# Carrying destinations and weights with the rows of two expert layers, and weaving a route chain with shared rows

## The chip, the cores and the metric

One core of a Trainium2 chip runs the whole program; the other cores are idle. The metric is the device time of one execution in microseconds (us), lower is better. TensorE (PE) multiplies matrices, VectorE (DVE) and ScalarE (ACT) work on tiles, GpSimd (POOL) does small arithmetic and issues the indirect DMAs, SyncE (SP) issues the plain ones. The engines run their own instruction streams and meet at semaphores.

## The reference, cut to what matters

2048 tokens (16 blocks of 128 rows) of width 256 go through two decoder layers: attention, a convolution or a cross attention, and a mixture of experts, each followed by a layer norm. The change touches the two mixtures only.

```python
# layer 0: 8 experts, the best 2 of each token; rows and weights quantised in blocks of 32
scores = sigmoid(xf @ gate_w.T); _, sel = top_k(scores + expert_bias, 2)
top_scores = top_scores / (sum(top_scores) + 1e-20)
routed = xf[order // 2] * ts_sorted[:, None]          # weighted before the expert
h = silu(h1) * h3; routed_out = mxfp8_qdq(h) @ mxfp8_qdq(w2[e]).T
y0 = silu(xf @ sw1.T) * (xf @ sw3.T) @ sw2.T + routed_sum
# layer 1: 16 experts, the best 4 of each token
topk_w, topk_idx = top_k(softmax(x @ gate_w.T), 4); topk_w = topk_w / topk_w.sum(-1)
shared = silu_mul(x @ shared_gate_up.T, 704) @ shared_down.T * sigmoid(x @ shared_gate_vec.T)
y1 = shared + sum_e silu_mul(x @ w_gu[e].T, 176) @ w_d[e].T * cw[:, e]   # weighted after the expert
x = layernorm(x + y)
```

## The kernel before, in words

Both mixtures sort tokens by expert. A routing chain on DVE (class `Sorted`: `mark`, on PE `rank`, then `place`, `experts`) finds for every (token, choice) a slot in a table of expert tiles of 128 rows. POOL scatters the rows to that table in DRAM (`xbuf`), SP loads it tile by tile, PE and the others compute the expert, the result goes to `ybuf` in DRAM, and comes back to its token. A shared expert, computed for each block ("row" r) of 128 tokens, fills the time around it: the first `FIRST` rows before the expert tiles, the others after them. Engines run lists in program order; the order around the change is written out by hand.

**Layer 0, `sparse_mx_stage`.** DVE quantises the rows in pairs of blocks (`quantise`, 8 of them) beside shared rows 0 to 7; POOL issues 4 scatters a pair (L1325). Ten groups of 4 tiles follow: SP loads (L989), PE transposes (L1045) and multiplies (L1053), ACT applies silu, DVE multiplies (L1258) and quantises (L869 to L885, L1271), POOL subtracts in the middle of that (L1332), PE transposes and multiplies (L1072), ACT evicts into `mx_ysb` (L1157), SP stores contiguously (L992). Behind the groups POOL gathers each token's two results by its slots, one indirect DMA per block and choice (L1340, 32 in all, 4 blocks deep), woven with the powers for the layer norm (L1349). DVE walks shared rows 8 to 15 and, beside them, computes one eighth of the rotary angles per row (`angles(r - FIRST)`, L1186 to L1196, tiles `sin_t` and `cos_t`), and adds, sums up and normalises two blocks a row (`combine`, `normalise`, L1280, L154 to L157, L1286).

**Layer 1, `sparse_moe_stage`.** PE transposes all rows and computes logits. DVE then runs the whole route chain; only behind it stands the first `shared_hidden`, the product that frees a half of PE's double buffer `ps_h`:

```python
order.mark(nc, ch.link, g["iota"], idxf).then_inc(mask_ready, 1)
...
order.place(nc, ch.link, ps_rank, ps_count).then_inc(slots_ready, 1)
order.experts(nc, ch.link, g["number"]).then_inc(map_ready, 1)
ch.end()
```

so that PE does two of the up projections of row 0 (L1948), then `ranks()`, and waits. From `slots_ready` on POOL issues 64 scatters (L2240) of rows that carry one more number: the place in `ybuf` where the result belongs. 79 expert tiles follow 10 shared rows. For tile k SP loads `m_xs` (L1901, two buffers) after

```python
sp.wait_ge(xT_done, k - 1)
sp.wait_ge(place_ready, k - 1)
```

PE transposes it (L1986), multiplies (L2002), ACT applies silu, DVE multiplies (L2169) and turns the carried number into an index (L2172), PE transposes (L1994) and multiplies (L2011), DVE evicts (L2178), POOL scatters the result (L2250). Behind the tiles SP loads the results, now in token order, block by block (L1904), while PE does shared rows 10 to 15. DVE adds them with their weight, `weighted(i, k)` (L2192: for a pair i of blocks and choice k, two instructions of 256 columns), one pair a shared row, three steps late (`LAG`), and the layer norm of a pair follows (`statistics`). What is left of the 32 steps runs after PE's last row.

Of the kernel before, what the change touches and what calls it, by code (L numbers as in the profile page):

```python
# [6 lines left out]
F32 = mybir.dt.float32  # L7
BF16 = mybir.dt.bfloat16
I32 = mybir.dt.int32
U32 = mybir.dt.uint32  # L10
# [163 lines left out]
class Sorted:  # L174
# [22 lines left out]
    def mark(self, nc, link, iota, idxf):  # L197

        E, K, four = self.E, self.K, [P, self.K, NB, self.E]
        link(nc.vector.tensor_tensor(self.oh[:], iota[:, 0:E].unsqueeze(1).unsqueeze(1).to_broadcast(four),  # L200
                                     idxf[:, :, 0:K].rearrange("p b k -> p k b").unsqueeze(3).to_broadcast(four), ALU.is_equal))
        with nc.allow_low_precision(reason="the sums are 0 or 1"):
            link(nc.vector.tensor_reduce(self.mask[:, 4:4 + NB, :], self.oh.rearrange("p k b e -> p b e k"), AX.X, ALU.add))  # L203
        link(nc.vector.tensor_tensor(self.win2[:], self.mask[:, 1:4 + NB, :], self.mask[:, 0:3 + NB, :], ALU.add))
        return nc.vector.tensor_tensor(self.win4[:], self.win2[:, 2:3 + NB, :], self.win2[:, 0:1 + NB, :], ALU.add)
# [10 lines left out]
    def place(self, nc, link, ps_rank, ps_count):  # L216
# [5 lines left out]
        for i, d in enumerate(self.steps):  # L222
# [3 lines left out]
                                            ALU.mult, ALU.add))  # L226
        link(nc.vector.tensor_tensor(self.slots.rearrange("p k b e -> p k (b e)"), self.oh.rearrange("p k b e -> p k (b e)"),
# [663 lines left out]
def sparse_mx_stage(nc, g, w, th, q, w13q, w2q, pos_dram, cos_t, sin_t, zeroed, xbuf, ybuf, ahead):  # L891
# [9 lines left out]
    FIRST, DEPTH = 8, 4  # L901
# [3 lines left out]
    with ExitStack() as ctx:  # L905
# [12 lines left out]
        xq = sb("xq", [P, NB, K, D], BF16)  # L918
# [7 lines left out]
            ("xs", [P, T, D]), ("xeT", [P, T, KC, P]), ("hq", [P, T, F]), ("hqT", [P, T, F // P, P])))  # L926
# [5 lines left out]
        got = [sb(f"got{i}", [P, K, D]) for i in range(DEPTH)]  # L932
# [16 lines left out]
            sem("up_done"), sem("ssilu"), sem("sh_ready"), sem("sT_done"), sem("sT_in"), sem("sy_done"), sem("acc_ready"))  # L949
        xs_in, y_stored = [sem(f"xs_in{u}") for u in range(2)], [sem(f"y_stored{u}") for u in range(2)]  # L950
# [23 lines left out]
        with nc.Block() as block:  # L974
            @block.sync
            def _(sp):
                w.fetch(sp)
                sp.dma_start(pos[:], pos_dram).then_inc(angles_in, 16)
# [5 lines left out]
                def period(j, u, has):  # L984
                    k = 2 * j + u
                    if has(0):
                        if not isinstance(k, int) or k >= 2:
                            sp.wait_ge(xe_done, k - 1)
                        sp.dma_start(xs[u][:], xbuf[bass.ds(k * T * P, T * P), :].rearrange("(t p) d -> p t d", p=P)).then_inc(xs_in[u], 16)  # L989
                    if has(-3):  # L990
                        sp.wait_ge(y_in, 2 * (k - 2))
                        sp.dma_start(ybuf[bass.ds((k - 3) * T * P, T * P), :].rearrange("(t p) d -> p t d", p=P),  # L992
                                     ysb[1 - u][:]).then_inc(y_stored[1 - u], 16)

                groups(period, sp, 0, 3)
# [108 lines left out]
            def _(act):  # L1104
# [31 lines left out]
                def period(j, u, has):  # L1136
# [11 lines left out]
                    if has(-1):  # L1148
# [4 lines left out]
                        for i in range(2):  # L1153
                            act.wait_ge(y_done, 2 * (k - 1) + i + 1)
                            if i == 0 and has(-3):
                                act.wait_ge(y_stored[1 - u], 16 * (j + (u - 1) // 2))
# [18 lines left out]
            def _(dve):  # L1175
# [51 lines left out]
                def quantise(i):  # L1227
                    v, m = (a.rearrange("p r k (n j) -> p (r k n) j", j=MXBL) for a in (xv[i % 2], xm))
                    q = xq[:, QROWS * i:QROWS * i + QROWS].rearrange("p r k (n j) -> p (r k n) j", j=MXBL)
# [6 lines left out]
                    mx_clip(nc, cx.link, q, v, xmost[:, :]).then_inc(xq_ready, 1)  # L1236
# [39 lines left out]
                def combine(b):  # L1276
                    dve.wait_ge(acc_ready, b + 1)
                    dve.wait_ge(got_in[b % DEPTH], 16 * K * (b // DEPTH + 1))
# [39 lines left out]
            def _(pool):  # L1318
                pool.wait_ge(slots_ready, 1)
                pool.wait_ge(zeroed.sem, zeroed.total)  # L1320
                for b in range(NB):
# [6 lines left out]
                def period(j, u, has):  # L1328
                    k = 2 * j + u
                    if has(0):  # L1330
                        pool.wait_ge(hm_ready, k + 1)
                        nc.gpsimd.tensor_tensor(hv[u][:], hv[u][:], hm[u][:], ALU.subtract).then_inc(hr_ready, 1)  # L1332

                groups(period, pool, 0, 0)

                def gather(b):
                    if b >= DEPTH:
                        pool.wait_ge(sums, K * (b - DEPTH + 1))
                    for k in range(K):
                        nc.gpsimd.indirect_dma_start(got[b % DEPTH][:, k, :], None, ybuf,  # L1340
                                                     bass.IndirectOffsetOnAxis(ap=slot_u[:, k, b:b + 1], axis=0)).then_inc(got_in[b % DEPTH], 16)

                for u in range(2):
                    pool.wait_ge(y_stored[u], 16 * (G // 2))
                for b in range(DEPTH):
                    gather(b)
                for b in range(NB):
                    pool.wait_ge(ve_ready, b + 1)
                    nc.gpsimd.tensor_tensor(rstd[:, b:b + 1], ve[:, b:b + 1], g["mhalf"][:, 0:1], ALU.pow).then_inc(rstd_ready, 1)  # L1349
                    if b + DEPTH < NB:  # L1350
                        gather(b + DEPTH)
# [458 lines left out]
XW = D + 1  # L1810
# [3 lines left out]
def sparse_moe_stage(nc, g, w_sh, w_ex, marks_dram, zeroed, xbuf, ybuf, out):  # L1814
# [7 lines left out]
    FIRST = 10  # L1822
    QROWS, NPAIR = 2, NB // 2
    DEPTH, NYB, LAG = 10, 4, 3
# [593 lines left out]
```

## Time and profile before

| | us |
|---|---|
| median of 3 runs | 2020.06 (2018.81 to 2023.79) |
| the profiled execution, its own time | 2011.0 |
| its span, first to last instruction | 2009.2 |
| PE busy | 1641.1 (82%) |
| DVE busy | 1185.8 (59%) |
| ACT busy | 897.5 (45%) |
| POOL busy | 690.8 (34%) |

The profile is of one execution; its times run from the first instruction. Layer 0's mixture lies at about 409 to 680 us, layer 1's at 1599 to the end. Shares over the whole span average stages with different limits. A granted clock of 1.0 is TensorE at 2.4 GHz, 0.5 is 1.2 GHz.

### The profile page before, as it was taken

Reading aid. Unit: us, or ns where it says so; the run is one execution under the profiler, and the core shown is the slowest. Engines: PE = TensorE matmul, PEld = TensorE weight load, DVE = VectorE, ACT = ScalarE, POOL = GpSimd, SP = SyncE. Lnnn points to the kernel's source line nnn. Section 1 sums busy time; section 2 is a strip of 40 time slices with the busy share of each in tenths; the row PEclk is TensorE's granted clock in tenths of the full one; section 3 lists DMA queues with packets and bytes.
Section 4 is the critical chain, followed back from the end, with each engine's and each line's share of the span. In section 5 each row is a group of like instructions: output and inputs, shape, how many; then the busy total and the mean of one; then the engine's idle time right before and its main releaser. Section 6 shows DMA issues by size and latency. Waiting matters only on the chain. (4 is left out here: it accounts for less than half of the span.)

```text
span 2009.2 us, 29801 instructions
## 1 busy us (share of the span) xinstructions
PE 1641.1 (82%) x8274; PEld 1084.2 (54%) x8294; DVE 1185.8 (59%) x2835; ACT 897.5 (45%) x2842; POOL 690.8 (34%) x685
## 2 busy tenths in 40 slices
PE   4877779754456488878999999999999779999995
PEld 3555544432233266645666666666666556676663
DVE  2888748679796545545666666666666342233246
ACT  3665520041341278745555555555555312333334
POOL 0333247214226400124344444344434037333321
PEclk9888889676777699988999999999999869999998
DMA  3111720010122100200000000000010152233352
GB/s 106 40 43 39 273 89 0 0 48 27 58 84 74 40 11 13 104 25 6 8 6 8 5 5 5 8 5 8 5 50 0 58 155 103 92 103 98 97 188 78
DMA packets 59949, 108.74 MB, mean 54 GB/s; under 512 B 8971, under 2 KB 44587, under 8 KB 59147
## 3 DMA queue, kind: packets, MB, share of 16 engines
q1 hardware_dynamic: 49443, 81.42, 12.1%
q0 software_dynamic: 9424, 25.08, 3.7%
q10 hardware_dynamic: 1008, 1.31, 0.2%
q8 instruction: 39, 0.64, 0.1%
q14 instruction: 35, 0.29, 0.0%
HBM read 60.10 MB, written 41.39 MB: 51 GB/s over the span
## 5 line engine op out<-in xcount | busy, mean ns | idle before, releaser
L1594 ACT ACTIVATE x_prob<-x_s,x_nb,x_rs 128x256 f32<-128x256 f32 x256 | 142.5, 562 | 183.5 <-DVE x_nb L1703 183.2
L510 ACT ACTIVATE a_prob<-a_ps_s,a_nmax 128x128 f32<-128x128 f32 x512 | 181.0, 400 | 17.1 <-DVE a_nmax L601 17.0
L1761 POOL TENSOR_TENSOR xT<-x_own,x_other 128x512 f32<-128x512 f32 x64 | 81.0, 1266 | 161.2 <-DVE x_other L1646 136.1
L1504 PE MATMUL x_s<-x_kT,x_qT 128*128 128x256 f32 x512 | 134.3, 386 | 0.0
L1522 PE MATMUL x_o<-x_pT,x_v 128*128 128x512 f32 x256 | 123.5, 605 | 6.3 <-ACT x_pT L1602 6.3
L1453 PE MATMUL x_F<-w_x_wq,x_xT 128*128 128x512 f32 x256 | 121.9, 599 | 7.2 <-ACT x_kT L1585 7.2
L2250 POOL DMA_INDIRECT moe_out<-m_ysb,m_place_u x79 | 75.7, 959 | 142.8 <-DVE m_ysb L2178 134.4
L510 ACT ACTIVATION_READ_ACCUMULATOR a_prob<-a_ps_s,a_nmax 128x1 f32 x512 | 122.8, 240 | 0.0
L1530 PE MATMUL x_p<-w_x_wo,xT 128*128 128x256 f32 x512 | 113.1, 379 | 0.0
L2002 PE MATMUL m_bank<-w_ex_gu,m_xTt 128*128 x316 | 108.6, 467 | 0.3 <-ACT m_xTt L2103 0.3
L2169 DVE TENSOR_TENSOR m_h<-m_bank,m_sl 128x176 f32<-128x176 f32 x79 | 27.0, 342 | 135.8 <-ACT m_sl L2113 135.8
L1530 PEld LDWEIGHTS x_p<-w_x_wo,xT 128*128 128x128 f32 x512 | 96.1, 190 | 12.9 <-issue 0.5
L1948 PE MATMUL m_bank<-mxq,xT 128*128 128x352 f32 x256 | 91.5, 486 | 9.7 <-DVE m_hs L2155 9.2
L1707 DVE RECIPROCAL x_rsum<-x_sums 128x2 f32<-128x2 f32 x128 | 21.3, 166 | 129.2 <-ACT x_prob L1594 129.2
L1504 PEld LDWEIGHTS x_s<-x_kT,x_qT 128*128 128x128 f32 x512 | 90.5, 194 | 7.9
L1701 DVE TENSOR_REDUCE x_mx<-x_s 128x2 f32<-128x512 f32 x128 | 87.6, 684 | 11.2 <-PE x_s L1504 7.4
L1711 DVE TENSOR_SCALAR x_prob<-x_prob,x_rsum 128x256 f32<-128x256 f32 x256 | 90.2, 394 | 4.5
L1515 PEld LDWEIGHTS x_p<-ident,x_prob 128*128 128x128 f32 x512 | 62.3, 142 | 47.8 <-issue 42.2
L2011 PE MATMUL m_bank<-w_ex_down,m_hT 88*128 x316 | 81.3, 379 | 0.5 <-ACT m_hT L2108 0.5
L1515 PE MATMUL x_p<-ident,x_prob 128*128 128x128 f32 x512 | 78.0, 275 | 4.2 <-DVE x_prob L1711 4.2
L695 POOL TENSOR_TENSOR a_rstd<-a_ve,mhalf 128x1 f32<-128x1 f32 x32 | 17.6, 549 | 181.1 <-DVE a_ve L157 181.1
L1602 ACT COPY x_pT<-x_p 128x512 f32<-128x512 f32 x128 | 75.8, 592 | 7.4 <-PE x_p L1515 7.0
(324 smaller groups left out, 4018.6 us busy)
## 6 DMA issues: line engine op xcount, KB each, us to landing
moe_in<-zero SPq DMA_DIRECT2D x20, 514.0 KB, 15.9
m_xs<-moe_in SPq DMA_DIRECT2D x79, 128.5 KB, 2.1
w_ex_gu<-moe_out SPq DMA_DIRECT2D x16, 512.0 KB, 7.4
a_wv<-in_L_ffn_mxw SPq DMA_DIRECT2D x12, 512.0 KB, 3.6
w_ex_gu<-in_L_ffn_expert_gu SPq DMA_DIRECT2D x1, 5632.0 KB
mx_out<-mx_ysb SPq DMA_DIRECT2D x10, 512.0 KB, 3.2
a_xs<-XA SPq DMA_DIRECT2D x32, 128.0 KB, 3.0
w_ex_down<-in_L_ffn_expert_down SPq DMA_DIRECT2D x1, 2816.0 KB
```

Source lines behind the costliest of these rows:

```text
L510: m = nc.scalar.activation(prob[:, h, :], ps_s[:, bank, at, :], ACT.Exp, bias=nmax[:, bank, at:at + 1], accum_out=sums[u][:, h:h + 1])
L1453: m = nc.tensor.matmul(F[bank].rearrange("p r d -> p (r d)"), x[:, kc, :], w[:, kc, :], start=kc == 0, stop=kc == KC - 1)
L1504: m = nc.tensor.matmul(ps_s[i % 2][:, e, :], qT[u][:, h // REP, h % REP, :], kT[u][:, h // REP].rearrange("p t s -> p (t s)"), start=True, ...
L1515: m = nc.tensor.transpose(ps_p[:, kt, e, :], prob[i % 2][:, e, kt * P:(kt + 1) * P], ident[:])
L1522: m = nc.tensor.matmul(ps_o.rearrange("p r d -> p (r d)"), v[u][:, kt, j * HD:(j + 1) * HD], pT[j % 2][:, kt].rearrange("p r s -> p (r s)" ...
L1530: m = nc.tensor.matmul(ps_y, oT[:, h, :], wo[:, h, :], start=h == 0, stop=h == H - 1)
L1594: m = nc.scalar.activation(prob[i % 2][:, e, :], ps_s[i % 2][:, e, :], ACT.Exp, bias=nb[:, h:h + 1], scale=rs[u][:, h:h + 1], accum_out=su ...
L1701: nc.vector.tensor_reduce(mx[:, hs], ps_s[i % 2][:], AX.X, ALU.max).then_inc(S["max_ready"], 1)
L1711: m = nc.vector.tensor_scalar(prob[i % 2][:, e, :], prob[i % 2][:, e, :], rsum[:, h:h + 1], None, ALU.mult)
L1948: m = nc.tensor.matmul(ps_h[e % 2], xT[:, r, kc, :], wsg[:, kc, e, :], start=kc == 0, stop=kc == KC - 1)
L2002: m = nc.tensor.matmul(ps_h[u], xTt[u][:, kc, :], weg[:, kc, bass.ds(e, 1), :].rearrange("p a f -> p (a f)"), start=kc == 0, stop=kc == KC ...
L2011: m = nc.tensor.matmul(ps_y[u], hT[u][:, i, :], wed[:, bass.ds(e, 1), i, :].rearrange("p a d -> p (a d)"), start=i == 0, stop=i == 1)
```

## The change

Layer 0: a row scattered to the table carries its destination in `ybuf` as well (two more bfloat16 columns that hold one float32). DVE turns the four numbers of a tile's rows into indices at the start of each group. Instead of SP storing a group, POOL scatters its four tiles, behind the subtraction of the next group; instead of 32 gathers, SP loads 16 blocks in token order, 8 deep, into the group's buffers. The first five angle steps (`GAP`) move ahead of the groups; the other three stay beside shared rows 8 to 10.

Layer 1: six `shared_hidden` are placed inside the route chain, two more right behind it, `experts` goes behind row 2, `ranks()` behind the first up projection of row 1. 13 shared rows stand ahead of the tiles and 3 behind. A row carries its weight too, which DVE applies with the product of the expert's hidden row, so that the last additions are plain ones of 512 columns. `m_xs` gets four buffers, freed by the hidden row of four tiles earlier. The results are loaded for two blocks at a time, 5 pairs deep.

```diff
@@ sparse_mx_stage
-    FIRST, DEPTH = 8, 4
+    FIRST, DEPTH, GAP = 8, 8, 5
-                    if has(-3):
-                        sp.wait_ge(y_in, 2 * (k - 2))
-                        sp.dma_start(ybuf[...], ysb[1 - u][:]).then_inc(y_stored[1 - u], 16)
+                def values(b):
+                    sp.dma_start(got[b % DEPTH][:], ybuf[MXSPARE + b * P * K:MXSPARE + (b + 1) * P * K, :]...)
@@ DVE, start of period(j, u)
                     if has(0):
+                        dve.wait_ge(marks_in, 16)
+                        dve.wait_ge(xs_in[u], 16 * j + 16)
+                        nc.vector.tensor_tensor(place_u[:, bass.ds(k * T, T)].unsqueeze(2), xs[u][:, :, D:MXW].bitcast(F32),
+                                                spare[:, bass.ds(k * T, T)].unsqueeze(2), ALU.max).then_inc(place_ready, 1)
@@ DVE, around the groups
                 dve.wait_ge(xq_ready, NPAIR)
+                for i in range(GAP):
+                    angles(i)
                 groups(period, dve, 0, 1)
...
-                    angles(r - FIRST)
+                    if r - FIRST + GAP < 8:
+                        angles(r - FIRST + GAP)
@@ POOL
-                groups(period, pool, 0, 0)
+                for k in range(G + 1):
+                    if k < G:
                         pool.wait_ge(hm_ready, k + 1)
+                        nc.gpsimd.tensor_tensor(hv[k % 2][:], hv[k % 2][:], hm[k % 2][:], ALU.subtract).then_inc(hr_ready, 1)
+                    if k:
+                        pool.wait_ge(place_ready, k)
+                        for t in range(T):
+                            if t % 2 == 0:
+                                pool.wait_ge(y_in, 2 * (k - 1) + t // 2 + 1)
+                            n = T * (k - 1) + t
+                            nc.gpsimd.indirect_dma_start(ybuf, ...place_u[:, n:n + 1]..., ysb[1 - k % 2][:, t, :], None)
-                    for k in range(K):
-                        nc.gpsimd.indirect_dma_start(got[b % DEPTH][:, k, :], None, ybuf, ...slot_u[:, k, b:b + 1]...)
@@ sparse_moe_stage
-    FIRST = 10
+    FIRST = 13
-    DEPTH, NYB, LAG = 10, 4, 3
+    DEPTH, NYB, LAG = 5, 4, 3
@@ SP
-                    if not isinstance(k, int) or k >= 2:
-                        sp.wait_ge(xT_done, k - 1)
-                        sp.wait_ge(place_ready, k - 1)
+                    if not isinstance(k, int) or k >= NYB:
+                        sp.wait_ge(h_ready, k - NYB + 1)
@@ PE
-                    if r == 0 and e == 1:
+                    if r == 1 and e == 0:
                         ranks()
@@ DVE
                 ch.link(m)                                   # the maxima
+                shared_hidden(0, 0)
...
                 ch.link(nc.vector.tensor_copy(idxf[:], idx[:]))
+                shared_hidden(0, 1)
+                order.mark(..., between=lambda i: shared_hidden(0, 2 + i)).then_inc(mask_ready, 1)
...
+                shared_hidden(1, 0)
                 dve.wait_ge(rank_done, 1)
+                order.place(..., between=lambda i: shared_hidden(1, 1)).then_inc(slots_ready, 1)
+                shared_hidden(1, 2)
+                shared_hidden(1, 3)
-                        nc.vector.tensor_tensor(h[u][:], ps_h[u][:, FI:2 * FI], sl[u][:], ALU.mult).then_inc(h_ready, 1)
+                        nc.vector.scalar_tensor_tensor(h[u][:], ps_h[u][:, FI:2 * FI], xs[v][:, D + 1:XW], sl[u][:], ALU.mult,
+                                                       ALU.mult).then_inc(h_ready, 1)
-                        nc.vector.scalar_tensor_tensor(acc[:, b, :], got[b % DEPTH][:, k, :], wk[:, b, k:k + 1], acc[:, b, :],
-                                                       ALU.mult, ALU.add).then_inc(sums[u], 1)
+                    nc.vector.tensor_tensor(both, both, got[i % DEPTH][:, :, k, :], ALU.add).then_inc(sums, 1)
```

## Rows read from the trace of the kernel before

**Rows 1.** Windows: stretch, its length, busy us (count) by engine, granted clock, DMA.

```profile
506.50:516.70 10.20, 2.17 (x11) 1.44 (x13) 0.00 (x0) 1.40 (x2) 1.73 (x2) 0.50 0.32 96
516.70:612.00 95.30, 51.44 (x305) 29.61 (x308) 85.47 (x130) 44.59 (x77) 23.52 (x10) 0.77 0.22 70
623.00:680.20 57.20, 26.64 (x54) 12.72 (x52) 47.06 (x115) 7.89 (x13) 45.83 (x45) 0.66 0.23 69
1619.30:1639.60 20.30, 6.06 (x20) 3.38 (x19) 18.09 (x79) 2.40 (x5) 2.73 (x3) 0.58 0.50 106
1726.40:1936.50 210.10, 203.08 (x944) 146.73 (x944) 65.65 (x235) 75.77 (x236) 74.61 (x78) 0.99 0.32 97
```

**Rows 2.** Waits of DVE, 615.3 to 680.2 us: total, times, longest.

```profile
DVE XA L1286 <- POOL mx_rstd L1349: 5.2, 8, 1.9
DVE xT L1280 <- DMA mx_got<-mx_out,mx_slot_u: 3.4, 2, 2.7
```

**Rows 3.** Timeline of layer 0: start, duration, instruction, idle before it.

```profile
507.58 0.96 POOL L1325 DMA_INDIRECT mx_in<-mx_xq,mx_slot_u  x1 [0.30 <-issue]
...
568.30 2.35 POOL L1332 TENSOR_TENSOR mx_hv<-mx_hv,mx_hm 128x1024 f32<-128x1024 f32 x1 [6.38 <-DVE mx_hv L1271]
...
623.02 0.89 DVE L1280 TENSOR_TENSOR xT<-xT,mx_got 128x256 f32<-128x256 f32 x2 [2.74 <-DMA mx_got<-mx_out,mx_slot_u]
...
630.06 1.45 DVE L1190 TENSOR_SCALAR cos_t<-cos_t 128x2048 f32<-128x2048 f32 x1
...
637.03 2.28 DVE L1192 SCALAR_TENSOR_TENSOR sin_t<-cos_t,sin_t 128x2048 f32<-128x2048 f32 x1
...
637.74 2.38 POOL L1340 DMA_INDIRECT mx_got<-mx_out,mx_slot_u  x1 [0.30 <-issue]
```

**Rows 4.** Waits of PE in layer 1's route chain, 1619.3 to 1639.6 us.

```profile
PE m_bank L1948 <- DVE m_hs L2155: 8.3, 1, 8.3
PE m_bank L209 <- DVE m_win L205: 5.9, 1, 5.9
```

**Rows 5.** Chain that ended last: start, duration, piece; route chain, shared rows, tiles.

```profile
1637.61 1.47 DVE m_expf L237
...
1652.87 1.38 PE m_bank L1948 x4
...
1661.25 1.38 PE m_bank L1948 x4
...
1735.24 1.19 PE m_bank L2002 x4
...
1745.35 1.19 PE m_bank L2002 x4
...
1811.19 3.69 DMA m_xs<-moe_in
```

**Rows 6.** Timeline of SP, where the first tile loads are issued.

```profile
1721.68 8.53 SPq L1901 DMA_DIRECT2D m_xs<-moe_in  x4
```

**Rows 7.** Waits of PE in the tile stretch, 1726.4 to 1936.5 us.

```profile
PE m_bank L1986 <- DMA m_xs<-moe_in: 6.0, 5, 1.5
```

**Rows 8.** Groups of DVE by line and shape: count, busy us, mean ns, idle before.

```profile
L1642 DVE TENSOR_TENSOR x_own<-x_F,x_tabs 128x512 f32<-128x512 f32 x96 | 65.2, 679 | 0.0
...
L2160 DVE SCALAR_TENSOR_TENSOR xT<-m_bank,m_sig,XA 128x256 f32<-128x256 f32 x16 | 7.7, 481 | 7.2 <-PE m_bank L1965 7.2
L2169 DVE TENSOR_TENSOR m_h<-m_bank,m_sl 128x176 f32<-128x176 f32 x79 | 27.0, 342 | 135.8 <-ACT m_sl L2113 135.8
L2172 DVE TENSOR_TENSOR m_place_u<-m_xs,m_marks 128x1 f32 x68 | 10.4, 153 | 0.0
```

**Rows 9.** Timeline of DVE at the end: two pairs of blocks.

```profile
1989.69 3.26 DVE L2192 SCALAR_TENSOR_TENSOR xT<-w_ex_gu,m_wk,xT 128x256 f32<-128x256 f32 x8
1994.92 0.48 DVE L2160 SCALAR_TENSOR_TENSOR xT<-m_bank,m_sig,XA 128x256 f32<-128x256 f32 x1
...
1995.44 3.26 DVE L2192 SCALAR_TENSOR_TENSOR xT<-w_ex_gu,m_wk,xT 128x256 f32<-128x256 f32 x8
```

More of the change, by code:

```diff
@@ L931, in sparse_mx_stage @@
         hleast, hmost = ([sb(f"{n}{u}", [P, NX]) for u in range(2)] for n in ("hleast", "hmost"))
[L932 removed]
+        got = [a[:, K * i:K * (i + 1), :] for a in hv + hm for i in range(T // K)]
         stats, mv, ve, rstd = sb("stats", [P, 6]), sb("mv", [P, NB, 2]), sb("ve", [P, NB]), sb("rstd", [P, NB])
@@ L985, in period @@
                     k = 2 * j + u
[L986 to L995 removed]
+                    if not isinstance(k, int) or k >= 2:
+                        sp.wait_ge(xe_done, k - 1)
+                        sp.wait_ge(place_ready, k - 1)
+                    sp.dma_start(xs[u][:], xbuf[bass.ds(k * T * P, T * P), :].rearrange("(t p) d -> p t d", p=P)).then_inc(xs_in[u], 16)
+                def values(b):
+                    sp.dma_start(got[b % DEPTH][:], ybuf[MXSPARE + b * P * K:MXSPARE + (b + 1) * P * K, :].rearrange(
+                        "(p k) d -> p k d", k=K)).then_inc(got_in[b % DEPTH], 16)
+                groups(period, sp, 0, 0)
+                for u in range(2):
+                    sp.wait_ge(y_stored[u], 16 * T * (G // 2))
+                for b in range(NB):
+                    if b >= DEPTH:
+                        sp.wait_ge(sums, K * (b - DEPTH + 1))
+                    values(b)
             @block.tensor
@@ L1844, in sparse_moe_stage @@
         room = Room(weg.rearrange("p c e f -> p (c e f)"))
-        got = [room.take([P, RK, D]) for i in range(DEPTH)]
+        got = [room.take([P, 2 * RK, D]).rearrange("p (r k) d -> p r k d", r=2) for i in range(DEPTH)]
         stats, mv, ve, rstd = sb("stats", [P, 2, 6]), sb("mv", [P, NB, 2]), sb("ve", [P, NB]), sb("rstd", [P, NB])
@@ L1867, in sparse_moe_stage @@
         got_in = [sem(f"got_in{i}") for i in range(DEPTH)]
-        sums = [sem(f"sums{u}") for u in range(2)]
+        sums = sem("sums")
         shift, minus, shifted = sb("shift", [P, NB]), sb("minus", [P, NB]), sem("shifted")
@@ L1913, in _ @@
                     sp.wait_ge(y_stored[i], 16 * ((TILES + NYB - 1 - i) // NYB))
-                for b in range(NB):
-                    if b >= DEPTH:
-                        sp.wait_ge(sums[b % 2], RK * ((b - DEPTH) // 2 + 1))
-                    values(b)
+                for i in range(NPAIR):
+                    if i >= DEPTH:
+                        sp.wait_ge(sums, RK * (i - DEPTH + 1))
+                    values(i)
                 for b in range(NB):
@@ L2197, in statistics @@
                         b = 2 * i + u
-                        dve.wait_ge(sums[u], RK * (i + 1))
+                        dve.wait_ge(sums, RK * (i + 1))
                         layer_norm_stats(nc, cb.link, acc[:, b, :], stats[:, u, :], mv[:, b, :], ve[:, b:b + 1], fence).then_inc(ve_ready, 1)
-                for r in range(FIRST):
+                accumulate(0)
+                for r in range(2, FIRST):
                     for e in range(SE):
                         shared_hidden(r, e)
-                    if r:
-                        accumulate(r - 1)
+                    accumulate(r - 1)
+                    if r == 2:
+                        order.experts(nc, ch.link, g["number"]).then_inc(map_ready, 1)
+                        ch.end()
                 accumulate(FIRST - 1)
```

140 lines of the change are left out of this document (72 added, 68 removed).

## The prediction, made before the changed kernel was built

> **What bounds the kernel now.** I read the page for where the two mixtures lie, then windows over their stages, the waits inside them, the chain that ended last, and the timeline where two engines meet. No engine bounds the whole; each stage has its own limit.
>
> Layer 0, ahead of the groups: DVE has nothing at all to do for 10.2 us, while the last scatters leave and the first tiles come in (506.5 to 516.7) [rows 1]. In the groups DVE is busy 85.5 of 95.3 us, POOL only 23.5 [rows 1]; one group takes 2.35 + 6.38 = 8.73 us, as POOL's subtraction and its wait show [rows 3]. Behind the groups, from the first addition at 623.02 to 680.2, DVE is busy 47.1 of 57.2 us and PE 26.6 [rows 1, 3]: DVE sets the pace there, with waits for POOL's powers (5.2 us, queued behind gathers) and for gathered data (3.4, of which 2.7 ahead of the first addition) [rows 2].
>
> Layer 1: during the route chain PE works 6.1 of 20.3 us at a clock of 0.58 [rows 1] and waits 5.9 + 8.3 = 14.2 us for DVE [rows 4]. Then a shared row takes 1661.25 - 1652.87 = 8.38 us, PE-bound [rows 5]. In the tiles PE is busy 203.1 of 210.1 us [rows 1]; four tiles take 10.11, so 2.53 each [rows 5], and 79 of them 199.7: 10.4 us are lost, 6.0 of them in five waits for a tile load [rows 7], whose landing then shows in the chain itself, as the 3.69 us [rows 5]. At the very end DVE alone works off pairs of blocks [rows 9].
>
> **The change, layer 0.** *(a) Angles into the gap.* Each long step takes 2.28, each step of one input 1.45 or less [rows 3]; the five that move (long, short, short, long, long) are at most 2.28 x 3 + 1.45 x 2 = 9.7 us and fit into 10.2. They are not free: POOL's last scatter starts at 507.58 and needs 0.96, but an indirect DMA issued 0.71 us into a long step needed 2.38: it finished 0.81 after that step ended (637.03 + 2.28 = 639.31; 637.74 + 2.38 = 640.12) [rows 3]. So the last scatter waits for the first long step and perhaps for the two short ones: between 0 (both engines pass freely) and 9.7 us (it waits out all five). I take 2.6, a long step's rest and part of a short one: **+2.6**.
>
> The Trainium skill (SBUF — State Buffer, Who interferes with whom) says that DVE in a two-port mode, or with two SBUF inputs against a GpSimd instruction that reads SBUF, makes the later of the two wait for the whole instruction of the other. The 2.38 agrees in kind; by the rule taken literally the scatter waits for at least the one step it meets.
>
> *(b) An index step per group.* Like L2172, 0.153 [rows 8], on the engine that bounds the groups, ten times: **+1.5** (0 if it hides in the change from one instruction to the next). Its wait for `xs_in` costs nothing while tiles are loaded a group ahead; without that cover a load would add its landing. DVE's product of the group queues behind it, and PE behind that.
>
> *(c) POOL's four scatters per group.* 4 x (0.96 + 0.30) = 5.0 beside the subtraction's 2.35: 7.4 of 8.73, so they fit into the 6.38 [rows 3]: 0. Named cover gone, see the rival. SP loses ten stores: nothing waits for SP there.
>
> *(d) Values by SP instead of POOL gathers.* The last group's four scatters replace one store and the first gathers on the way to the first addition; the fourth meets an angle step. I put it 0.7 later: **+0.7** (-1 to +3).
>
> *(e) Behind the groups.* Angle steps 2 to 7 ran after 623.02: 1.45 + 3 x 2.28 + 1.45 + 2.28 = 12.0; only step 7 (2.28) stays behind the first addition, the two others run in the wait ahead of it: -9.7. The waits for POOL (-5.2) and the second wait for data (-0.7) go [rows 2]. What is late next is PE: 26.6 us of work at a clock of 0.66 in a stretch of 41.6 still fits, but in chains of product, transposes, eviction and down projection; I give back 1.2 (0 to 4): **-14.4**.
>
> Layer 0 sums to 2.6 + 1.5 + 0.7 - 14.4 = **-9.6**.
>
> **Layer 1.** *(f) Weave.* The products inside the chain let PE do up projections 3 to 6 in its wait: at 1.38 [rows 5] over the clock of 0.58 [rows 1] 2.4 each, 9.5 in all; the chain grows by the products ahead of the ranks, four at 0.34 [rows 8] partly overlapped, 1.1. Bounds 0 and the 14.2 of waiting [rows 4]: **-8.4**. `experts` (two steps of 1.47 and a short one [rows 5]) leaves the chain and lands between rows 2 and 3, where the next product queues behind it; bounds 0 and 3.1, I take **+0.7**.
>
> *(g) Three rows ahead.* **+25.1** (3 x 8.38) there. Row 2 would start at 1644.5, the last row's downs 11 pitches later, at 1736.7; before they started at 1652.87 + 8 x 8.38 = 1719.9, beside the first tile load at 1721.68 [rows 5, 6]. The scatters move later by what the chain grows (six products, one wait, perhaps 3 us), so the tiles lie ready about 12 us early. Were that cover gone, PE would wait for them.
>
> *(h) Tiles.* Loads now leave four tiles ahead, so the 6.0 of waits go [rows 7], with what the pipeline needs to fill after each, and the wait for the first load. Bounds 6.0 and 10.4; I take **-8.5**. The product with a weight column costs more: L2160's form has 481 for 256 columns, L2169 342 for 176; with the slope between 342 and L1642's 679 for 512 (1.0 per column) that is 481 - 80 = 401, or 0.06 more [rows 8]. It lies beside PE's down projection of the tile before; exposed it would cost 79 x 0.06 = 4.7. I take 0.
>
> *(i) The end.* Three rows of four steps, 12 steps or three pairs, lose their cover. Before: 21 of 32 steps ran beside PE's rows, 11 after; now 9 and 23. An open pair took 1995.44 - 1989.69 - 0.52 for the shared row's addition between = 5.23 [rows 9]; four plain additions of 512 at 0.68 [rows 8] + 0.04 replace the 3.26: 4.85. So -25.1 + 3 x 4.85 - 2.75 x 0.38 = **-11.5**. An addition might take 0.55 to 0.8 (512 columns at 1.0 ns, or two of the eight instructions of 0.41): that is +-3.
>
> Layer 1 sums to -8.4 + 0.7 + 25.1 - 8.5 - 11.5 = **-2.6**. Together -12.2: the profiled execution's 2011.0 becomes 1998.8, its span of 2009.2 about 1997. The median of the runs, 2020.06, stands 9.1 above the profiled execution; I carry the difference over: **2007.8 us**.
>
> **Rivals.** A change within 0.3%, 6 us, can hardly be told from none here; 2014.0 is that line.
>
> *Angles starve the last scatter (chance 0.13).* It waits out all five steps, 9.7 instead of 2.6: 2007.8 + 7.1 = 2014.9. For it: the 2.38 [rows 3]. Against: POOL was queued first and steps have ends.
>
> *The weave weaves nothing (0.10).* PE stays at the low clock, each product waits for its projection, the ranks come as late as PE gains: 8.4 lost, 2016.2. For it: the clock of 0.58 [rows 1]. Against: DVE has work for 18 of 20 us in which PE can run.
>
> *POOL becomes the bound of the groups (0.07), the other side.* If each issue takes 2.38 instead of 0.96 because DVE's long instructions surround it, POOL needs 2.35 + 4 x 2.68 = 13.1 a group, 4.3 over 8.73; nine groups, 39 us: 2047. It decides for slower once a group passes 8.73 + (12.2 + 6)/9 = 10.8, an issue of 1.8. For it: a group's DVE is 90% busy [rows 1]. Against: the scatter at 507.58 follows its predecessor at the plain step [rows 3], though DVE was idle by then. The Trainium skill's rule above (SBUF — State Buffer, Who interferes with whom), applied to every issue, is this rival.
>
> *More than I count (0.15).* PE's clock rises with the weave and behind the groups, all of 14.2 and of 10.4 is won: -5.8 - 1.9, and 1.2 of (e): 1998.9.
>
> *As worked out (0.55),* 2002 to 2013 by the bounds of its own terms.
>
> **How the numbers follow.** Faster by over 0.3%: 0.54 of the likeliest, all 0.15 of the best, 0.06 and 0.03 of the two that straddle the line: 0.78. The same: 0.01 + 0.07 + 0.07 + 0.01 = 0.16. Slower: 0.06. The range leaves out half of the best case and of POOL's: 1998 to 2017.
>
> **What would show it.** Right: the first addition of layer 0 about 5 us later, its end 10 us earlier with no wait for powers; POOL at some 7.4 of 8.7 us per group, that pitch longer by 0.15; in layer 1 PE waits of about 5 us in the chain, no tile waiting for its load, tiles starting about 17 us later, DVE finishing 12 us sooner behind them. Wrong: a group pitch of 9 or more (POOL bound), a product that waits for the subtraction, a last scatter that ends after 512, a PE that waits for `h`, or additions that take over 0.8.

## The result, and the profile after

The changed kernel takes 1991.8 us (median of 4 runs, 1989.91 to 1993.06); the kernel before, run beside it, 2019.94 (2018.81 to 2023.79). The ratio is 0.986, interval 0.9837 to 0.9883: 28 us less. The forecast was 2007.8 us, 12 less, with a range of 1998 to 2017. The sign was right, the size was not, and the range missed the time by 6 us.

The profiled execution of the changed kernel took 1993.06 us with a span of 1991.3. Against the span of 2009.2 before, that is 17.9 less, not 28. So two questions stand: where the traces saved 17.9 instead of 12.2, and where the other 10 us are, which the two traces don't show. Two stretches hold what the change touches, and I measure them in every trace from here on: *stage 0*, from layer 0's first product to DVE's last instruction in it, 270.9 us before and 258.3 after; *stage 1*, from layer 1's first instruction to the end, 409.4 before and 401.0 after. What lies between is the same code and took 918 to 921 in all traces. Stage 0 begins 405.7 to 412.8 us after the first instruction, by the execution. From before to after, the two stages became 21.0 us shorter, and what lies ahead of and between them 3.1 longer; that makes the 17.9.

Windows of the changed kernel (columns as in [rows 1]): the gap ahead of the groups, the groups, the back part of layer 0, layer 1's chain from the last logits to row 2, and its tiles.

```profile
508.40:518.50 10.10, 1.01 (x8) 0.78 (x8) 9.66 (x9) 0.83 (x1) 3.57 (x2) 0.50 0.25 72
518.50:614.00 95.50, 53.75 (x304) 30.12 (x304) 86.09 (x139) 43.89 (x78) 65.74 (x45) 0.73 0.20 68
628.30:669.20 40.90, 19.32 (x53) 9.91 (x52) 36.20 (x110) 7.85 (x13) 10.47 (x16) 0.80 0.30 91
1610.00:1631.30 21.30, 18.76 (x68) 11.35 (x69) 17.62 (x85) 5.62 (x16) 2.46 (x4) 0.88 0.48 102
1728.00:1930.00 202.00, 200.49 (x945) 149.87 (x946) 69.67 (x235) 77.25 (x237) 73.92 (x77) 1.00 0.33 100
```

The gap is full of DVE work now (9.66 of 10.10). In the groups POOL is busy 65.74 us instead of 23.52 [rows 1], while the stretch stays the same length. The back part takes 40.9 us instead of 57.2. In the chain PE is busy 18.76 of 21.30 us, where it was 6.06 of 20.30, and has a granted clock of 0.88 instead of 0.58. In the tiles it is busy all but 1.5 us.

Timeline of POOL's last scatter of rows beside the first angle steps, changed kernel (compare the scatter at 507.58 and the pair at 637.03 in [rows 3]):

```profile
508.27 0.96 POOL L1357 DMA_INDIRECT mx_in<-mx_xq,mx_slot_u  x1 [0.30 <-issue]
508.60 2.29 DVE L1206 TENSOR_TENSOR sin_t<-mx_posf,mx_freq 128x2048 f32<-128x2048 f32 x1
509.54 2.73 POOL L1357 DMA_INDIRECT mx_in<-mx_xq,mx_slot_u  x1 [0.30 <-issue]
510.93 1.23 DVE L1208 TENSOR_SCALAR cos_t<-sin_t 128x2048 f32<-128x2048 f32 x1
```

The last scatter took 2.73 instead of 0.96: it ended 0.11 behind the short step that follows the long one (512.27 against 512.16), and did not wait for all five. It ended past 512, which the prediction named as a sign of being wrong; but stage 0 began 1.6 later in this execution, which leaves 510.6 on the clock of the kernel before, and all five steps were not waited out. The sentence of the Trainium skill (SBUF — State Buffer, Who interferes with whom) that I weighed agrees in kind for this one instruction, which waited for one step more than the one it met. The scatters of the groups, changed kernel, by line (count, busy, mean ns, idle before):

```profile
L1370 POOL DMA_INDIRECT mx_out<-mx_ysb,mx_place_u x40 | 50.0, 1251 | 11.8 <-issue 10.4 <-ACT mx_ysb L1177 1.3
```

Their mean is 1.25 us, between the plain 0.96 and the 1.8 from which POOL would have bounded the groups. So the two engines meet now and then, and inside the groups it costs at most the 0.07 us by which a group's pitch grew (8.76 to 8.83). The last scatter of the last group is another matter: it began 0.91 us into a long angle step and took 3.08 (timeline of both engines, changed kernel).

```profile
620.31 2.28 DVE L1212 SCALAR_TENSOR_TENSOR sin_t<-cos_t,sin_t 128x2048 f32<-128x2048 f32 x1
621.22 3.08 POOL L1370 DMA_INDIRECT mx_out<-mx_ysb,mx_place_u  x1 [0.30 <-issue]
622.97 1.22 DVE L1214 TENSOR_SCALAR sin_t<-sin_t 128x2048 f32<-128x2048 f32 x1
```

It ended again 0.11 behind the short step, and the values are loaded only when it has landed: some 2.1 us on the way to the first addition.

DVE's longest wait of the changed kernel behind the groups:

```profile
DVE xT L1306 <- DMA mx_hv<-mx_out: 3.7, 1, 3.7
```

PE's waits in its route chain:

```profile
PE m_bank L213 <- DVE m_win L209: 1.3, 1, 1.3
PE m_bank L1972 <- DVE m_hs L2152: 1.2, 1, 1.2
```

And PE's longest wait in its tiles:

```profile
PE m_bank L2010 <- DVE xT L2189: 1.2, 1, 1.2
```

The waits for POOL's powers (5.2 us in [rows 2]) are gone; the one for the first values is 3.7 instead of 2.7, because the last group's scatters must land first, the one of 3.08 us last of all. In the chain 14.2 us of waiting [rows 4] became 2.5. No tile waits for its load: the row of 6.0 us in [rows 7] has no counterpart here. At the very end a pair of blocks takes 1968.01 - 1963.38 = 4.63 us, by DVE's timeline of the changed kernel (compare [rows 9]):

```profile
1963.38 2.87 DVE L2221 TENSOR_TENSOR xT<-xT,w_ex_gu 128x512 f32<-128x512 f32 x4
...
1968.01 2.87 DVE L2221 TENSOR_TENSOR xT<-xT,w_ex_gu 128x512 f32<-128x512 f32 x4
```

### The profile page after: what moved, and what is told of

It is laid out like the page before. It is cut to its first block and busy times, and to the rows that moved or that the text cites. A ratio compares the mean times of both kernels' runs of the same rounds, so it can differ in the third digit from the quotient of the medians.

```text
span 1991.3 us, 29753 instructions
## 1 busy us (share of the span) xinstructions
PE 1635.7 (82%) x8294; PEld 1084.1 (54%) x8294; DVE 1185.3 (60%) x2814; ACT 900.3 (45%) x2842; POOL 704.4 (35%) x694
## 3 DMA queue, kind: packets, MB, share of 16 engines
q1 hardware_dynamic: 46483, 80.53, 12.2%
## 5 line engine op out<-in xcount | busy, mean ns | idle before, releaser
L2198 DVE SCALAR_TENSOR_TENSOR m_h<-m_bank,m_xs,m_sl 128x176 f32<-128x176 f32 x79 | 31.7, 401 | 127.4 <-ACT m_sl L2137 127.4
L1725 DVE TENSOR_REDUCE x_mx<-x_s 128x2 f32<-128x512 f32 x128 | 87.5, 684 | 12.7 <-PE x_s L1528 8.9
## 6 DMA issues: line engine op xcount, KB each, us to landing
mx_in<-zero SPq DMA_DIRECT2D x5, 516.0 KB, 14.2
```

The costliest lines, as they stand in the source:

```text
L1725: nc.vector.tensor_reduce(mx[:, hs], ps_s[i % 2][:], AX.X, ALU.max).then_inc(S["max_ready"], 1)
```

## The experiments

Two theories stood at the start. *Theory 1*: the profiled execution of before was a faster one than most, and the time by which others are longer is removed by the change. *Theory 2*: profile and timed runs differ for a reason that has nothing to do with the trace. Then, for the 17.9: the weave is worth all of PE's waiting and the clock besides, against the waits alone.

| run | edit | us, median (from, to) | ratio to before, interval | stage 0 | stage 1 |
|---|---|---|---|---|---|
| e1 | the kernel before again | 2018.76 (2000.52, 2021.48) | 1.000 (0.9965, 1.0034) | 270.9 | 403.4 |
| e2 | layer 0's part alone | 2000.48 (1992.29, 2006.11) | 0.9932 (0.9904, 0.9961) | 258.6 | 416.8 |
| e3 | layer 1's part alone | 2005.25 (1999.81, 2007.69) | 0.9946 (0.9921, 0.9971) | 270.9 | 403.2 |
| e4 | changed, no weave | 2005.98 (2002.3, 2008.55) | 0.9957 (0.9931, 0.9982) | 258.5 | 414.5 |
| e5 | changed, late loads | 2005.58 (1992.68, 2010.8) | 0.9921 (0.9895, 0.9947) | 258.6 | 418.1 |
| e6 | before, four load buffers | 2001.0 (1998.34, 2003.51) | 0.9911 (0.9882, 0.9941) | 271.2 | 400.0 |
| e7 | changed, 12 rows in front | 1986.93 (1986.41, 1990.16) | 0.9837 (0.981, 0.9863) | 258.6 | 397.4 |
| e8 | changed, 11 rows in front | 1986.87 (1983.33, 1989.78) | 0.9842 (0.9814, 0.987) | 258.7 | 397.9 |
| e9 | changed, angles back | 1998.43 (1993.9, 2000.2) | 0.9923 (0.9899, 0.9947) | 263.5 | 401.7 |
| e10 | e4, PE kept busy | 2003.33 (1996.79, 2005.48) | 0.994 (0.9917, 0.9963) | 258.6 | 412.0 |
| e11 | changed, again | 1993.88 (1993.01, 1993.94) | 0.9897 (0.9849, 0.9945) | 258.4 | 401.1 |
| e12 | 12 rows in front, again | 1987.11 (1984.34, 1991.52) | 0.986 (0.981, 0.991) | 258.5 | 397.5 |
| e13 | before, +4 small products | 2011.89 (2006.87, 2021.01) | 0.9998 (0.9966, 1.003) | 270.9 | 404.5 |
| e14 | before, +8 | 2010.68 (2006.74, 2020.93) | 0.9993 (0.9964, 1.0022) | 271.1 | 406.4 |
| e15 | before, +12 | 2009.41 (2004.43, 2019.69) | 0.9982 (0.9956, 1.0007) | 271.1 | 406.3 |
| e16 | before, +16 | 2018.69 (2011.22, 2025.93) | 1.0026 (0.9998, 1.0055) | 271.0 | 416.2 |

e1 to e4 ran beside a kernel before of 2015.47 (35 runs, 2001.47 to 2024.43), e5 to e8 beside 2020.43 (13), e9 to e12 beside 2017.14 (18), e13 to e16 beside 2017.89 (31). The stages are each of the run's one profiled execution.

**e1, the kernel before again.** No edit.

> The kernel before, unchanged, to see whether its profiled execution (2011.0) stands for its timed runs (2018.8 to 2023.8). Theory 1, the profiled execution was a fast exception: a ratio of 1.000 within 0.002 and a new profile at 2017 to 2024, with a place in the trace that is some 9 us longer than in the first profile. Theory 2, something that only timed executions pay and that the change removes: the new profile again at about 2011, and the timed runs at 2020.

Its runs spread over 21 us: five of twelve lie at 2000 to 2007, seven at 2018 to 2021. The new profile is of the lower kind (2006.73), and stage 1 took 403.4 us in it, 6.1 less than in the first profile, while stage 0 is equal. PE waited for no tile load at all, against five in [rows 7]. The profile did not fall at 2017 to 2024, so theory 1 got no trace of a long execution here. Theory 2 forecast a profile at about 2011 again with timed runs at 2020; neither held, and profiled and other executions share one spread. All four runs of the kernel before beside the first result were of the long kind, which is luck: the 28 us hold against those, and beside e11, with 18 runs of both kinds, the changed kernel is 2017.14 - 1993.88 = 23.3 faster.

**e2 and e3, each layer alone.** The stage of the other layer is that of the kernel before.

> Only layer 0's part of the change. By the two traces its stage became 12.6 us shorter (from the first product of the stage to DVE's last instruction; the prediction said 9.6). Theory 1: 2020 - 12.6 = 2007.4, ratio 0.9938. If the 9 us between profile and timed runs of the kernel before lie in layer 0: about 1998, ratio 0.989.

> Only layer 1's part of the change. By the two traces this stage, from its first instruction to the end, became 8.5 us shorter (prediction 2.6). Theory 1: 2020 - 8.5 = 2011.5, ratio 0.9958. If the 9 us between profile and timed runs lie in layer 1 (tile loads, scatters, value loads): about 2002.5, ratio 0.991.

Beside 2015.47, layer 0 alone brings 15.0 us and layer 1 alone 10.2. Layer 0's part is seen whole in stage 0, 270.9 to 258.6, and in no trace with it is stage 0 shorter than 258.3; no 9 us are hidden in it. The changed layer 1 took 403.2 us in e3 and 401.0 in the changed kernel; what the 2.2 are stays open. The trace of e2 is what was missing: layer 1 is there as it was before, and its stage took 416.8 us, because every eighth tile waited for its load (PE's waits, tile stretch of e2):

```profile
PE m_bank L2010 <- DMA m_xs<-moe_in: 12.7, 10, 1.4
```

So the old layer 1 takes 403.4 us with no late load, 409.4 with five and 416.8 with ten. The execution of e1 without a late load took 2006.73; with the 13.4 of ten late loads it would be 2020.1, where the long runs lie.

**e4, the weave undone.**

```diff
-                    if r == 1 and e == 0:
+                    if r == 0 and e == 1:
                         ranks()
...
-                shared_hidden(0, 0)
...
-                order.mark(nc, ch.link, g["iota"], idxf, between=lambda i: shared_hidden(0, 2 + i)).then_inc(mask_ready, 1)
+                order.mark(nc, ch.link, g["iota"], idxf).then_inc(mask_ready, 1)
...
-                order.place(nc, ch.link, ps_rank, ps_count, between=lambda i: shared_hidden(1, 1)).then_inc(slots_ready, 1)
-                shared_hidden(1, 2)
-                shared_hidden(1, 3)
+                order.place(nc, ch.link, ps_rank, ps_count).then_inc(slots_ready, 1)
+                order.experts(nc, ch.link, g["number"]).then_inc(map_ready, 1)
+                ch.end()
```

> The changed kernel with layer 1's route chain unwoven (all products of shared rows behind the chain, ranks after two up projections, the expert numbers inside the chain); 13 rows in front, carried weights and the rest as changed. Theory 1, the weave is worth the 14.1 us that the traces show from the last logits to row 2, because it also brings TensorE to its full clock some 29 us earlier: 1991.8 + 14 = 2006, and a granted clock of 0.5 until about 25 us after the logits. Rival, it is worth the 7.7 of the prediction (waits alone): 1999.5. Rival, it is hidden because the expert tiles wait for their scatters: under 1995.

It loses 2005.98 - 1991.8 = 14.2 us (12.1 against e11, the changed kernel on the same chip), and stage 1 is 13.5 longer; 7.7 was refuted. PE's waits in its chain are those of [rows 4] again:

```profile
PE m_bank L1972 <- DVE m_hs L2152: 8.3, 1, 8.3
PE m_bank L213 <- DVE m_win L209: 5.8, 1, 5.8
```

**e10, no weave but a busy PE.**

```diff
+                    def busy(n):
+                        for i in range(KC * n):
+                            nc.tensor.matmul(bank[6][:, 0:2 * FI], xT[:, 0, i % KC, :], wsg[:, i % KC, 0, :], start=i % KC == 0, stop=i % KC == KC - 1)
                     if r == 0 and e == 1:
+                        busy(2)
                         ranks()
+                        busy(6)
```

> The kernel without the weave (e4_no_weave), but TensorE multiplies into an unused bank while it waits: two products' worth ahead of the ranks, six behind them, whose results nobody reads. It tells the clock's part of the weave from the part of the waits. If the clock is at 1.0 when the chain ends, the three projections behind the chain take 1.2 instead of the 2.2 us that they took in e4: 3 us less from the last logits to row 2 (32.5 instead of 35.5), 2006.0 - 3 = 2003. Rival, nearly all of the weave's 14 us is the clock: 1995 or less. Rival, the clock is nothing: 2006.

From the last logits to DVE's first product of row 2 it took 32.6 us where e4 took 35.6. The three projections right behind the chain, timeline of PE in e4:

```profile
1629.39 6.63 PE L1972 MATMUL m_bank<-mxq,xT 128*128 128x352 f32 x12 [8.35 <-DVE m_hs L2152]
```

And in e10:

```profile
1627.46 3.71 PE L1972 MATMUL m_bank<-mxq,xT 128*128 128x352 f32 x12
```

The granted clock was 0.57 from 1629.3 to 1636.1 in e4 and 1.00 from 1627.4 to 1631.2 in e10. The clock alone is worth 3 of the weave's 14 us, and stage 1 of e10 is still 11.0 longer than the changed kernel's: that comes from the waits that PE fills (14.2 - 2.5 = 11.7 in the rows).

**e5 and e6, the loads.** In e5 the changed kernel gets back the two waits `xT_done, k - 1` and `place_ready, k - 1` ahead of a load; its four buffers stay. In e6 the kernel before gets four buffers:

```diff
-                    k, u = 4 * j + v, v % 2
-                    if not isinstance(k, int) or k >= 2:
-                        sp.wait_ge(xT_done, k - 1)
-                        sp.wait_ge(place_ready, k - 1)
-                    sp.dma_start(xs[u][:], ...).then_inc(xs_in[u], 16)
+                    k = 4 * j + v
+                    if not isinstance(k, int) or k >= NYB:
+                        sp.wait_ge(xT_done, k - NYB + 1)
+                        sp.wait_ge(place_ready, k - NYB + 1)
+                    sp.dma_start(xs[v][:], ...).then_inc(xs_in[v], 16)
```

> The changed kernel, but a tile's load leaves only when the transposition and the index step of two tiles earlier are done, as before the change; the four buffers stay. Theory, the stalls of the tile stretch come from the short lead: pitches of about 3.9 us come back at every eighth tile in some executions, none in others; single times between 1990 and 2006, median 1993 to 2003. Rival, the stalls had another cause (the POOL scatters, or the position of the tiles in time): no long pitch, all runs within 1990 to 1993 as the changed kernel's.

> The kernel before with four load buffers for layer 1's tiles, loads leaving four tiles ahead, and nothing else changed. Theory: its runs gather at the lower end of the kernel before (2000 to 2007) and lose the upper cluster (2016 to 2024), median about 2004, ratio about 0.994. Rival, the spread comes from another place: the same spread, median 2015, ratio 1.000.

e5 spreads again (1992.68 to 2010.8) and is 13.8 above the 1991.8 in the median. Its trace has nine waits at every eighth tile, 13.5 us; stage 1 took 418.1 instead of 401.0. As its four buffers stayed, it is the lead of the loads that counts. In e6 the spread is gone (four runs within 5.2 us), and the four buffers alone bring 19.4 us beside a kernel before of 2020.43; stage 1 tells of 16.8 against ten late loads (416.8 to 400.0). PE's waits in the tiles of e5:

```profile
PE m_bank L2011 <- DMA m_xs<-moe_in: 13.5, 9, 1.9
```

The late loads themselves are still there in e6, only nobody waits for them. One of them, DMAs in a window of 2.3 us around it (issues: count, KB each, us to landing; the usual landing is 2.1):

```profile
q8 instruction: 1, 0.02, 4.3%
...
m_xs<-moe_in SPq DMA_DIRECT2D x1, 128.5 KB, 3.9
```

**e7, e8 and e12, fewer rows in front.** `FIRST` is 12, 11, and 12 again on one chip with the changed kernel (e11).

> The changed kernel with 12 shared rows ahead of the tiles and 4 behind. A row ahead costs 8.38 us on TensorE. The last scatter ends 17.3 us before the first hidden row of a tile where 9.3 were needed before the change, so one row can go without the tiles waiting for their rows. Behind the tiles a row is woven with additions; in the traces three rows fewer made that stretch 12.3 us shorter, 4.1 a row. So 1991.8 - 8.4 + 4.1 = 1987.5. Rival, a row behind costs as much as one ahead, because VectorE and the loads of results wait for it: 1991.8.

> The changed kernel with 11 rows ahead and 5 behind. The second row moved finds no more slack: 17.3 - 9.3 - 8.4 leaves -0.4, so the tiles now wait for the last scatter, and only about 8 of its 8.4 us are won; behind the tiles again 4.1 more. 1987.5 - 8 + 4.1 = 1983.6 if the slack reaches as far; if the tiles wait for the scatters at once (the slack was wrong by a row), 1991 or more.

> The changed kernel once more, as the base of this call on this chip. Expected 1990 to 1993, and beside it the kernel before between 2000 and 2024; a ratio between 0.984 and 0.993, by how many of the kernel before's runs have the ten long loads.

> 12 rows ahead of the tiles, on the same chip as the changed kernel itself. Theory: 4.3 us below it (8.4 won ahead, 4.1 lost behind). Rival: no difference, because what differed between chips made the 1986.9 of the first look.

With 12 rows stage 1 is 397.4 and 397.5 us, 3.6 under the changed kernel's 401.0 and 401.1 (4.3 expected), and the median 6.8 lower on the same chip, of which chance may hold a part: stage 0 begins where the execution puts it, 405.7 to 412.8 us. The tiles start 7.5 us earlier, and what lies behind them is 3.8 longer. With 11 rows nothing more is won: PE waits 5.5 us for the first tile's load, so the slack ended after one row and a quarter (the first hidden row of a tile came 10.7 us earlier, not 16.8). PE's waits there in e8:

```profile
PE m_bank L2010 <- DMA m_xs<-moe_in: 5.5, 1, 5.5
```

**e9, angles back behind the groups.** `GAP` is 0.

> The changed kernel with all eight angle steps of layer 0 back beside shared rows 8 to 15. Theory, by the prediction's term for them: five steps more after the first addition, 9.7 us, less the 1.9 that the trace shows them to cost ahead of the groups: 1991.8 + 7.8 = 1999.6, the stage's stretch from the first addition to VectorE's last instruction at about 50 us instead of 41. Rival, behind the groups something else sets the pace once POOL's waits are gone, and the steps hide there: 1990 to 1993.

4.6 us slower than the changed kernel on the same chip, stage 0 5.2 longer; 7.8 was expected. The five steps do cost what they were priced at behind the first addition, by the window of e9 from its first addition on:

```profile
623.60:673.90 50.30, 24.50 (x61) 12.80 (x60) 45.62 (x115) 8.22 (x15) 12.50 (x16) 0.75 0.23 74
```

And that of the changed kernel:

```profile
628.40:669.20 40.80, 19.29 (x52) 9.91 (x52) 36.17 (x110) 7.82 (x13) 10.47 (x16) 0.80 0.30 91
```

50.3 - 40.8 = 9.5 us, 9.7 forecast. But the first addition comes 4.3 us earlier in e9, counted from the stage's first product (1.9 of it ahead of the groups): DVE hardly waits there for the values (0.4 us instead of 3.7), so moving the steps buys in part a wait. e9 also shows what the angle steps do to the scatters: without a step already under way, the last scatter ahead of the groups took 0.95 us, not 2.73, and the last one of the groups 0.96, not 3.08, though a long step began 0.24 us behind its start (e9, timeline):

```profile
618.60 0.96 POOL L1370 DMA_INDIRECT mx_out<-mx_ysb,mx_place_u  x1 [0.30 <-issue]
618.84 2.29 DVE L1206 TENSOR_TENSOR sin_t<-mx_posf,mx_freq 128x2048 f32<-128x2048 f32 x1
```

These two scatters account for nearly all of the 4.3.

**e13 to e16, where PE's instruction blocks end.** Late loads come at every eighth tile, and a packet of 16 KB of an instruction queue comes at every eighth tile too. In eight tiles PE runs 256 instructions (95 products, 95 weight loads and 66 waits and branches between 1765.0 and 1785.3 in the trace of the kernel before). Read packet by packet, in the traces of kernels with two buffers a load is late when that packet starts 0.5 to 1.5 us behind the load's issue (its own packets go at about 1.0 to 1.7), and not when it starts at 1.55 or later; in e4, e5 and e6 some at 1.6 to 1.9 were late as well.

The load's own packets show how. Of its 128, 120 have ended by 1.8 us after the issue; the last eight, one in sixteen, begin only when the 16 KB packet has ended, and then follow one another at about 0.1 us. This is so in 69 of the 75 loads behind a kernel's first four, over all traces, that took 2.75 us or more; in the other six the 16 KB packet ended too early to tell. None of the 75 lacks such a packet. DMAs of the kernel before, 2.39 to 3.21 us behind the issue of a late load (1811.19, [rows 5]), whose 16 KB packet ended at 2.42; q1 carries the loads:

```profile
q0 software_dynamic: 45, 0.12, 42.7%
q1 hardware_dynamic: 8, 0.01, 7.0%
```

And the same stretch behind the issue of a load that was on time (1793.27), with no packet of q1:

```profile
q0 software_dynamic: 47, 0.13, 48.1%
```

To move the 16 KB packet, the kernel before gets N products of one column ahead of the first tile, with N of 4, 8, 12 and 16, whose results nobody reads:

```diff
+                for i in range(N):
+                    nc.tensor.matmul(bank[7][:, 0:1], xT[:, 0, 0, :], gw[:, 0, 0:1], start=True, stop=True)
                 all_tiles()
```

> The kernel before with 4 one-column products (each a weight load and a product, 8 instructions) on TensorE ahead of the first tile; nobody reads their result. TensorE runs 256 instructions in eight tiles, 32 in one, and one 16 KB packet of the instruction queue comes every eight tiles, so 8 instructions move it by a quarter of a tile, 0.63 us earlier against the loads: from 1.0 to 2.0 us behind a load's issue to 0.4 to 1.4. Theory, that packet makes the load late: nearly all runs late, the lower cluster of the kernel before (2000 to 2009) gone, median 2017 to 2024. Rival, it only goes with the late loads: both clusters as before.

> 8 such products, 16 instructions, half a tile: the packet at -0.3 to 0.7 us against a load's issue, ahead of that load's packets, which start at 0.96. A packet takes 0.9 to 1.6 us, so it still runs into them in part: between the two clusters, or in either. This one decides little; the quarter and the three quarters decide.

> 12 such products, 24 instructions, three quarters of a tile earlier, which is a quarter later against the neighbouring load: the packet at 1.6 to 2.6 us behind a load's issue, when its packets have gone (they end at 1.7) and before the next load's start (3.5). Theory: no late loads, the upper cluster (2016 to 2024) gone, median 2001 to 2010 with 1 to 2 us for the added products. Rival: both clusters as before.

> 16 such products, 32 instructions, a whole tile: the packet meets the neighbouring load at the same place as in the kernel before. Theory: both clusters as in the kernel before, median 2010 to 2020. It is the control for the added products themselves, which cost 1 to 3 us.

Three quarters of a tile did what was expected: nine of ten runs at 2004 to 2013, none of its loads over 2.6 us. A quarter did not: four of ten runs are long, one lies between (2013.97), five are not, and in its trace the packet lies, but for the first one, at 1.8 to 2.5 us behind a load, not at 0.4 to 1.4. Half a tile: four of ten. A whole tile: late loads in its trace (nine waits, 6.2 us), but the 16 products delay the first tile by 5.4 us, more than the 1 to 3 expected, and shift its runs by that much. DMAs of e16 in the first 0.7 us of a late load, in which the packet starts:

```profile
q8 instruction: 1, 0.02, 12.4%
...
m_xs<-moe_in SPq DMA_DIRECT2D x1, 128.5 KB, 3.3
```

And of e15 in the first 1.6 us of a load, with no such packet:

```profile
q0 software_dynamic: 48, 0.13, 22.3%
q1 hardware_dynamic: 127, 0.12, 21.9%
...
m_xs<-moe_in SPq DMA_DIRECT2D x1, 128.5 KB, 2.2
```

So the shift did not put the packet where it was to go: in the traces of e13, e14 and e15 it lies at about 1.8 to 2.6 us behind the load that it follows, but for one, whatever N, and that the place in the program alone sets when it comes is refuted. Whether moving the instructions changes how often loads are late is not shown: one long run of ten in e15, against 16 of 31 of the kernel before beside it (and two between), hints at it, and the other shifts don't. That the packet makes a load late rests on the packets above; what sets, in one execution, where it falls stays open.

## Why the prediction was wrong, point by point

**The step that failed** is the last one: "the median of the runs stands 9.1 above the profiled execution; I carry the difference over". That difference was not a constant: it was late tile loads, of which the profiled execution had five and the longest runs evidently ten. The change removes the waits for all of them, and its own median lies 1.3 below its profiled execution. Of the 16.0 us by which the forecast was too long, 10.4 are this step (9.1 and 1.3); the terms of the two stages were 8.8 short, and the stretches ahead of and between them took 3.1 back. With ten, stage 1 goes from 416.8 to 401.0, 15.8 us, and with stage 0's 12.6 that makes 28.4, against the 28.1 measured. No execution of the kernel before at 2020 us was itself profiled; the ten late loads are seen in e2, which has the same layer 1, and the size fits.

**Its root is term (h).** Tile loads were put at -8.5, with bounds of 6.0 and 10.4, from one execution. Against that execution it was right: -7.1 in the tiles and -1.2 ahead of them. Over the runs e6 shows 19.4. I saw five equal waits at equal distances and did not ask why the 35 tiles ahead of them had none.

**(f), the weave, was mis-sized**: -8.4 forecast, -14.0 in the trace (from layer 1's first instruction to DVE's first product of row 2, 54.9 to 40.9), 14.2 in e4. I moved four projections at the low clock into the waits; in fact PE filled 11.7 of 14.2 us, at a clock that rose during the chain, worth 3 (e10). `experts` cost 0.95 between rows 3 and 4 (0.7). The rival that counted all of it had a chance of 0.15 and gave 1998.9, since it too carried the 9.1 over.

**Layer 0 was near**, -9.6 against -12.6. (a) the gap +1.9 (2.6 forecast), nearly all of it the last scatter. (b) nine pitches of 0.07, +0.6 (1.5). (c) nothing, and POOL is no bound. (d) +0.8 (0.7): the fourth scatter met an angle step, as forecast, and took 3.08. (e) -16.3 (14.4): I gave back 1.2 to PE, which needed none of it, with 19.3 us of work in 40.9. What else differs, 0.3, I could not place.

**(g) and (i) held.** Three rows cost 25.1 in front, as forecast, and the end became 12.3 shorter (11.5 forecast, though its sum comes to 11.6); the additions take 0.69 each. The carried weight costs 0.06 a tile on DVE, as worked out (401 ns), and PE does not wait for it.

**What the sum hid.** In layer 1 the weave's 14 us, the rows' 25.1 and the end's 12.3 nearly cancel: e6, with four buffers and nothing else, has a stage 1 of 400.0, the whole change 401.0. The weave does not bring the tiles forward, because POOL's scatters start 38 us into the stage in both kernels and end at 120 to 122; it only makes room for rows in front of them, and 13 are one more than pay. 12 rows are 6.8 us faster on the same chip (e12 against e11).

## What to carry to other kernels

When the median of the runs and the profiled execution differ, find out what the difference consists of before it is carried over: equal waits at equal distances that begin in the middle of a loop are a sign that other executions have more or fewer of them, and a second profile of the same kernel is worth more than a finer sum. A transfer that leaves only about its own landing time ahead of its use is a gamble, and two more buffers can be worth more than a rearranged schedule. Work moved ahead of a fixed chain (here 64 scatters) pays only up to the end of that chain. A step moved into an idle gap of one engine can still hold up another engine's instruction that the next stage waits for (here two scatters, 1.8 and 2.1 us).

## What was not expected of the hardware

A 16 KB packet of the instruction queue that meets a load lengthened its landing from 2.1 us to between 2.8 and 4.2, once in 256 PE instructions: eight of the load's 128 packets waited until it had ended. The trace does not name the DMA engine of a packet; that one of the 16 was held by the 16 KB packet fits the eight, but is argued, not shown. The Trainium skill (Runtime: NRT & Kernel Launch, Instruction fetch mechanics) says that instructions are refilled in blocks of 16 KiB, 256 instructions, by a DMA queue of the sequencer's own; the packets and the count of 256 agree. It also calls the cost of crossing such a block's boundary mostly hidden: here the load that met the packet paid it, which cost nothing with four buffers (e6) and 12.7 us of waits with two (e2).
